# A decoder layer with routed experts: which engine waits for the last scatters, and how many buffers the third residual has

## The chip, the cores and the metric

The kernel runs on one core of a Trainium2 chip. The metric is the device time of one execution in microseconds. The kernel before took 197.84 us, the median of 3 runs (197.71 to 198.34). One more execution was profiled, and every time inside the kernel that is quoted here is from that one.

## What is computed

The input x has 8 sequences of 112 rows of 256 numbers; a context has 8 x 375 rows. The layer computes, in float32:

```
x = layernorm(x + causal_attention(x))          # 1
x = layernorm(x + cross_attention(context, x))  # 2
e = argmax(x @ gate_w.T + gate_b + expert_bias) # one of 8 experts for each row
h = relu(x @ w1[e] + b1[e])                     # 256 -> 1024
y = h @ w2[e] + b2[e]                           # 1024 -> 256
x = layernorm(x + y)                            # 3
```

## The kernel before

One program of five engine streams. SyncE (SP) issues loads and plain copies, GpSimd (POOL) issues the indirect transfers and the reciprocal square roots of the layer norms, ScalarE (ACT) does relu and copies, VectorE (DVE) the splitting of numbers in two halves, the sums and the layer norms, TensorE (PE) the products. Each stream is written out in order by hand, and the streams are tied by semaphores alone.

The two attentions go first, a sequence at a time. Then the rows are sorted to experts: a table gives for every tile of 128 rows which rows of x it gathers (`row_in`) and where its rows of the output go (`row_out`). There are at most COLS = 14 tiles. The first ALWAYS = 11 are always computed: one for each expert and three for experts with more than 128 rows. Tiles 11 to 13 stand in nested `If(i < used)` blocks at the end of each engine's stream (DVE lines 902 to 909, PE 1184 to 1192, ACT 593 to 600, POOL 434 to 441). In this execution there were 11 tiles, so each engine takes a branch past its blocks.

For tile i the last steps are these. PE does the second product into PSUM bank 4 + i % 2 and ends it with the bias (L1162, `y3_psum`). DVE `residual(i)` (L866 to L875) adds the gathered rows to it into `y3` (L873), takes the statistics of the rows (`ln_mean`, L640) and merges them (`ln_merge`, L647). POOL `rstd(3, i)` adds epsilon (L342) and takes the power -0.5 (L344). DVE `finish_rows(i)` (L877 to L881) normalises `y3` into `y3n[i % 2]` (L652) and signals `o_ready`. POOL `scatter(i)` (L409 to L415) waits for `o_ready` and writes the 128 rows to the output by an indirect DMA (L413), which counts up `scattered[i % 2]`.

In the loop over the 11 tiles, DVE does `residual(i - 2)` and `finish_rows(i - 2)` among the splitting work of tile i. After the loop it does `residual(9)`, `finish_rows(9)`, `residual(10)`, `finish_rows(10)` with nothing between (L899 to L901). `residual(i)` waits for `o_ready` of tile i - 1, since there is one `y3`:

```
if i:
    dve.wait_ge(s["o_ready"], i)
```

After tile 10, POOL waits for all scatters of the 11 tiles to have landed (L432, L433), then takes its branch past the tiles that may not run (L436). SP has had nothing to do since its last copy of expert weights (L328). At the end of the block each engine has a DRAIN, and then all five meet; the trace files these instructions under L63.

Of the kernel before, what the change touches and what calls it, by code (L numbers as in the profile page):

```python
# [28 lines left out]
ALU = mybir.AluOpType  # L29
# [3 lines left out]
P = 128  # L33
# [5 lines left out]
def decoder_layer(nc, x, ctx_in, w_qk, w_v, slope, wk, w_xv, bv, wq, bq, wo, bo,  # L39
                  gate_w, gate_b, expert_bias, w1, b1, w2, b2, out):  # L40
    B, S, D = x.shape
    SK = ctx_in.shape[1]
    E, _, F = w1.shape
    DC = D // P
    KC = 3
# [5 lines left out]
    COLS = E + SPILL  # L51
    ALWAYS = E + 3
    RING = 6
# [9 lines left out]
    with ExitStack() as stack:  # L63
# [3 lines left out]
        def sem(name):  # L67
            return stack.enter_context(nc.semaphore(name))
# [81 lines left out]
        room = Room()  # L150
# [21 lines left out]
        room = Room()  # L172
# [4 lines left out]
        xg = [room.take(P, D) for u in range(RING)]  # L177
        xgT_hi = [room.take(P, DC, P, dt=F16) for u in range(2)]
        xgT_lo = [room.take(P, DC, P, dt=BF16) for u in range(2)]
        y3 = room.take(P, D)  # L180
        y3n = [room.take(P, D) for u in range(2)]

        routing = Room()
# [3 lines left out]
        bank = [stack.enter_context(nc.psum_tensor(f"bank{n}", [P, 512], F32)) for n in range(8)]  # L187
# [23 lines left out]
        s = {n: sem(n) for n in names}  # L211
# [3 lines left out]
        def wait_quarter(e, i):  # L215

            e.wait_ge(quarter_sems[i % IN_FLIGHT], 16 * (i // IN_FLIGHT + 1))
# [3 lines left out]
        scattered = [s["scattered0"], s["scattered1"]]  # L221
# [16 lines left out]
        def raw(i, at, n):  # L238

            return w_all[:, (i + AHEAD) * QW + at:(i + AHEAD) * QW + at + n]  # L240
# [22 lines left out]
        @block.sync  # L263
        def _(sp):
            def load(name, dst, src):
                sp.dma_start(dst, src, allow_slow_non_contiguous=True).then_inc(s[name], 16)

            def load_weight(name, dst, src):
                load(name, dst, src.rearrange("(c p) e -> p c e", p=P))

            def load_ctx(b):
                if b >= CW:
                    sp.wait_ge(s["ccT_psum"], b - CW + 1)
                sp.dma_start(cw[b % CW].rearrange("p c d -> p (c d)"),
                             ctx_in[b].rearrange("(p c) d -> p (c d)", c=KC)).then_inc(c_in[b % CW], 16)

            def load_quarter(i):

                e, q = i // 4, i % 4
                if i >= IN_FLIGHT:  # L280
                    wait_quarter(sp, i - IN_FLIGHT)
                if i == 4 * E - 3:
                    sp.wait_ge(s["m_psum"], 1)
                if q < 2:
                    sp.dma_start(raw(i, 0, QW), w1[e, q * P:(q + 1) * P, :]).then_inc(quarter_sems[i % IN_FLIGHT], 16)
                else:
                    h = q - 2
                    src = w2[e, h * F // 2:(h + 1) * F // 2, :].rearrange("(c p) d -> p c d", p=P)
                    sp.dma_start(raw(i, 0, QW).rearrange("p (c d) -> p c d", d=D), src).then_inc(quarter_sems[i % IN_FLIGHT], 16)

            def store_x2(b):
                sp.wait_ge(s["x2_ready"], b + 1)
                sp.dma_start(x2_rows[b * S:(b + 1) * S, :], x2[b % 2][:, :]).then_inc(s[f"x2_stored{b % 2}"], 16)

            load("x0_in", x_all[:, 0, :], x[0])
            load("x_in0", x_all[:, 1:4, :], x[1:4].rearrange("b s d -> s b d"))
            load_weight("a_in", raw_wq, wq)
            load_weight("a_in", raw_wk, wk)
            load_quarter(0)
            load("x_in1", x_all[:, 4:B, :], x[4:B].rearrange("b s d -> s b d"))  # L300
            load_weight("m_in", raw_wo, wo)
            load_weight("m_in", raw_xv, w_xv)
            for i in range(1, 8):
                load_quarter(i)
            for b in range(CW):
                load_ctx(b)
            for i in range(8, 16):
                load_quarter(i)
            for n in range(B + 1):
                if n < B:  # L310
                    load_quarter(16 + 2 * n)
                    load_quarter(17 + 2 * n)
                if 1 <= n and n + CW - 1 < B:
                    load_ctx(n + CW - 1)
                if n >= 1:
                    store_x2(n - 1)


            sp.wait_ge(s["used_ready"], 2)
            sp.wait_ge(s["lo_ready"], QUARTERS)  # L320
            for k in range(ALWAYS - E):
                e = sp.value_load(spill_expert[0:1, k:k + 1], min_val=0, max_val=E - 1)
                if k == 2:
                    sp.wait_ge(s["h1_psum"], 1)
                    for copied in spill_in[:2]:
                        sp.wait_ge(copied, 16)
                to = (0 if k == 2 else 4 * E + 2 * k) * QW
                sp.dma_start(w_all[:, to:to + 2 * QW], w_all[:, bass.ds(e * 4 * QW, 2 * QW)]).then_inc(spill_in[k], 16)  # L328


        @block.gpsimd
        def _(pool):
# [76 lines left out]
            def scatter(i):  # L409

                pool.wait_ge(s["o_ready"], i + 1)
                waited(pool)
                pool.indirect_dma_start(out.rearrange("b s d -> (b s) d"),  # L413
                                        bass.IndirectOffsetOnAxis(ap=row_out[:, i:i + 1].bitcast(U32), axis=0),
                                        y3n[i % 2], None, bounds_check=last_row, oob_is_err=False).then_inc(scattered[i % 2], 16)  # L415
# [9 lines left out]
            for i in range(ALWAYS):  # L425
# [3 lines left out]
                    pool.wait_ge(s["y3_ready"], i + 1)  # L429
                    gather(i + RING)  # L430
                scatter(i)
            for u in range(2):  # L432
                pool.wait_ge(scattered[u], 16 * ((ALWAYS + 1 - u) // 2))  # L433
            with ExitStack() as deeper:
                for i in range(ALWAYS, COLS):
                    deeper.enter_context(pool.If(i < used))  # L436
# [166 lines left out]
        def _(dve):  # L603
# [32 lines left out]
            def ln_mean(n, y, rows, k):  # L636

                part = st[0:rows, 38 + 6 * n:44 + 6 * n]
                dve.wait_ge(s[f"y{n}_ready"], k + 1)
                dve.bn_stats(part, y).then_inc(s[f"y{n}_bn"], 1)  # L640

            def ln_merge(n, rows, k):

                part = st[0:rows, 38 + 6 * n:44 + 6 * n]
                dve.wait_ge(s[f"y{n}_bn"], k + 1)
                waited(dve)
                dve.bn_aggr(st[0:rows, 8 * n + 1:8 * n + 3], part).then_inc(s[f"y{n}_agg"], 1)  # L647

            def ln_apply(n, dst, y, rows, k):

                dve.wait_ge(s[f"y{n}_rstd"], k + 1)
                return dve.tensor_scalar(dst, y, st[0:rows, 8 * n + 1:8 * n + 2], st[0:rows, 8 * n + 2:8 * n + 3],  # L652
                                         ALU.subtract, ALU.mult)
# [97 lines left out]
            def do(ins, *after):  # L751

                order[0] += 1
                ins.then_inc(s["route2"], 1)
                return order[0]

            def need(n):
                dve.wait_ge(s["route2"], n)
# [86 lines left out]

            dve.wait_ge(s["table_psum"], 1)
            dve.tensor_copy(row_in[:, :], bank[7][:, 0:COLS]).then_inc(s["rows_in_ready"], 1)  # L847
            unused = y3[:, 0:COLS]
            need(do(dve.tensor_scalar(unused, bank[7][:, COLS:2 * COLS], -float(DROP), float(DROP), ALU.mult, ALU.add)))
            dve.tensor_tensor(row_out[:, :], bank[7][:, 0:COLS], unused, ALU.add).then_inc(s["rows_out_ready"], 1)  # L850
            split_lo(2)
# [13 lines left out]

            def residual(i):  # L866

                if i:
                    dve.wait_ge(s["o_ready"], i)
                else:  # L870
                    dve.wait_ge(s["rows_out_ready"], 1)
                dve.wait_ge(s["y3_psum"], i + 1)
                dve.tensor_tensor(y3, bank[4 + i % 2][:, 0:D], xg[i % RING], ALU.add).then_inc(s["y3_ready"], 1)  # L873
                ln_mean(3, y3, P, i)
                ln_merge(3, P, i)  # L875

            def finish_rows(i):  # L877

                if i >= 2:
                    dve.wait_ge(scattered[i % 2], 16 * (i // 2))  # L880
                ln_apply(3, y3n[i % 2], y3, P, i).then_inc(s["o_ready"], 1)  # L881

            dve.wait_ge(s["used_ready"], 2)
            used = dve.value_load(tiles_used[0:1, 0:1], min_val=E, max_val=COLS)
# [1 line left out]
            for i in range(ALWAYS):  # L886
                if i >= 2:
                    residual(i - 2)
                split_hidden(i, 0)
                if i >= 2:  # L890
                    finish_rows(i - 2)
                split_hidden(i, 1)
                if i + 1 < ALWAYS:
                    rows_lo(i + 1)
                split_hidden(i, 2)
                split_hidden(i, 3)
                if i < 6:
                    split_lo(1)
            for i in range(ALWAYS - 2, ALWAYS):  # L899
                residual(i)  # L900
                finish_rows(i)  # L901
# [314 lines left out]
```

## Time and profile before

| | |
|---|---|
| median of 3 runs | 197.84 us (197.71 to 198.34) |
| the profiled execution's own time | 194.94 us |
| its span, from the first to the last instruction | 193.1 us |
| mean granted TensorE clock | 0.953 |
| busy: PE, DVE, ACT, POOL | 83%, 67%, 51%, 37% of the span |

The profiled execution took 2.9 us less than the median of the others, and 1.84 us of its time lie outside its span. A name with a q behind it (POOLq) is that engine's sequencer: waits, branches and drains, in which the engine itself does not compute. "issue" is time for which the profile shows no wait.

### The profile page before, as it was taken

Reading aid. Unit: us, or ns where it says so; the run is one execution under the profiler, and the core shown is the slowest. Engines: PE = TensorE matmul, PEld = TensorE weight load, DVE = VectorE, ACT = ScalarE, POOL = GpSimd, SP = SyncE. Lnnn points to the kernel's source line nnn. Section 1 sums busy time; section 2 is a strip of 40 time slices with the busy share of each in tenths; the row PEclk is TensorE's granted clock in tenths of the full one; section 3 lists DMA queues with packets and bytes.
Section 4 is the critical chain, followed back from the end, with each engine's and each line's share of the span. In section 5 each row is a group of like instructions: output and inputs, shape, how many; then the busy total and the mean of one; then the engine's idle time right before and its main releaser. Section 6 shows DMA issues by size and latency. Waiting matters only on the chain.

```text
span 193.1 us, 4115 instructions
## 1 busy us (share of the span) xinstructions
PE 159.6 (83%) x1474; PEld 140.5 (73%) x1474; DVE 129.1 (67%) x344; ACT 99.4 (51%) x260; POOL 70.6 (37%) x112
## 2 busy tenths in 40 slices
PE   6699899986599888999984267899999999999900
PEld 6689777854488767888873266799998889999800
DVE  0215966778978786585654791898889888877630
ACT  2357476578478866776731604657553335543100
POOL 4481133465404511313331037306444654323340
PEclk9999999999979999999999558999999999999995
DMA  4999999389802784786370002201011257600000
GB/s 135 318 264 339 360 234 208 127 291 361 303 19 77 233 243 164 268 266 219 137 241 27 24 2 87 80 0 25 34 58 54 51 199 277 244 10 15 15 17 10
DMA packets 17350, 29.15 MB, mean 151 GB/s; under 512 B 1754, under 2 KB 13300, under 8 KB 16944
## 3 DMA queue, kind: packets, MB, share of 16 engines
q1 hardware_dynamic: 15280, 25.88, 42.4%
q0 software_dynamic: 1376, 2.45, 4.4%
q10 hardware_dynamic: 672, 0.52, 0.9%
q8 instruction: 14, 0.23, 0.5%
q14 instruction: 8, 0.07, 0.1%
HBM read 23.85 MB, written 2.37 MB: 136 GB/s over the span
## 4 chain that ended last, share of the span: by engine, by line
PE 33%; DVE 20%; DMA 6%; POOL 6%; issue 5%; ACT 2%; SPq 1%; DVEq 0%; POOLq 0%; ACTq 0%
PE bank L915 15%; DMA work<-in_ctx 5%; DVE w_all L667 4%; POOL st L344 4%; PE bank L1142 3%; DVE work L864 3%; PE bank L1144 3%; PE bank L1143 3%; DVE work L652 2%; DVE st L640 2%; PE bank L1159 2%; PE bank L1158 2%; PE bank L1160 2%; DMA work<-x_rows,row_in 2%; DVE work L862 2%
## 5 line engine op out<-in xcount | busy, mean ns | idle before, releaser
L667 DVE TENSOR_TENSOR w_all<-w_all 128x1024 bf16<-128x1024 f32 x32 | 38.3, 1217 | 0.0
L575 ACT ACTIVATE work<-bank,b1T 128x128 f32<-128x128 f32 x88 | 25.0, 370 | 25.1 <-PE bank L1144 25.1
L342 POOL TENSOR_TENSOR st<-st 112x1 f32<-112x1 f32 (+1 forms) x27 | 10.7, 397 | 65.9 <-DVE st L647 65.9
L447 ACT ACTIVATE w_all<-w_all 128x1024 f16<-128x1024 f32 x32 | 33.2, 1053 | 0.0
L1142 PE MATMUL bank<-work,w_all 128*128 128x128 f16 x176 | 30.1, 219 | 2.8 <-DVE work L857 2.8
L1143 PE MATMUL bank<-work,w_all 128*128 128x128 bf16 x176 | 30.1, 219 | 0.0
L1144 PE MATMUL bank<-work,w_all 128*128 128x128 f16 x176 | 30.0, 219 | 0.0
L447 ACT ACTIVATE work<-bank 128x224 f32<-128x224 f32 (+2 forms) x43 | 16.5, 386 | 23.1 <-PE bank L927 15.2
L1158 PE MATMUL bank<-w_all,work 128*128 128x256 f16 (+1 forms) x88 | 24.0, 273 | 0.0
L1159 PE MATMUL bank<-w_all,work 128*128 128x256 f16 (+1 forms) x88 | 24.0, 273 | 0.0
L1160 PE MATMUL bank<-w_all,work 128*128 128x256 bf16 (+1 forms) x88 | 24.0, 273 | 0.0
L344 POOL TENSOR_TENSOR st<-st 112x1 f32<-112x1 f32 (+1 forms) x27 | 21.3, 788 | 2.1
L915 PE MATMUL bank<-work 128*112 128x112 f32 (+2 forms) x72 | 16.3, 351 | 5.5 <-DVE work L831 3.7
L1142 PEld LDWEIGHTS bank<-work,w_all 128*128 128x128 f16 x176 | 17.2, 98 | 4.1 <-DVE work L857 4.1
L864 DVE TENSOR_TENSOR work<-work 128x256 bf16<-128x256 f32 x44 | 18.7, 425 | 1.5
L1143 PEld LDWEIGHTS bank<-work,w_all 128*128 128x128 f16 x176 | 17.2, 98 | 0.1
L1144 PEld LDWEIGHTS bank<-work,w_all 128*128 128x128 bf16 x176 | 17.2, 98 | 0.0
L406 POOL DMA_INDIRECT work<-x_rows,row_in x11 | 12.0, 1092 | 11.9 <-DVE row_in L847 9.5
L862 DVE CAST work<-work 128x256 f16<-128x256 f32 x44 | 12.8, 291 | 4.4 <-ACT work L575 4.3
L413 POOL DMA_INDIRECT out<-work,row_out x11 | 11.4, 1033 | 10.6 <-DVE work L652 9.0
L915 PEld LDWEIGHTS bank<-work 128*112 128x112 f32 (+1 forms) x72 | 9.1, 169 | 8.0 <-DVE work L831 3.8
L915 PE MATMUL bank<-pcT,work 125*128 125x112 f32 x96 | 13.4, 292 | 1.4 <-ACT pcT L447 1.4
(166 smaller groups left out, 320.0 us busy)
## 6 DMA issues: line engine op xcount, KB each, us to landing
w_all<-in_L_ffn_w SPq DMA_DIRECT2D x32, 512.0 KB, 9.8
w_all<-w_all SPq DMA_DIRECT2D x3, 1024.0 KB, 4.7
work<-in_ctx SPq DMA_DIRECT2D x8, 375.0 KB
x_rows<-x SPq DMA_DIRECT2D x8, 112.0 KB, 2.4
work<-in_x SPq DMA_DIRECT2D x1, 448.0 KB, 10.0
work<-in_x SPq DMA_DIRECT2D x1, 336.0 KB, 5.4
wqk_s<-in_L_attn_W_qk ACTq DMA_DIRECT2D x1, 256.0 KB, 3.7
w_all<-in_L_xattn_Wq SPq DMA_DIRECT2D x1, 256.0 KB, 6.0
```

The source lines that it names most:

```text
L344: pool.tensor_tensor(var, var, st[0:rows, 41:42], ALU.pow).then_inc(s[f"y{n}_rstd"], 1)
L447: return act.activation(dst, src, ACT.Copy, scale=scale)
L575: last = act.activation(hid[:, c * P:(c + 1) * P], bank[h][:, k * P:(k + 1) * P], ACT.Relu, bias=bias)
L667: dve.tensor_tensor(low(i // 4, i % 4, 0, QW), raw(i, 0, QW), high(i // 4, i % 4, 0, QW), ALU.subtract).then_inc(s["lo_ready"], 1)
L864: dve.tensor_tensor(hid_lo[i % 2][:, at], hid[:, at], hid_hi[i % 2][:, at], ALU.subtract).then_inc(s[f"lo{q}_ready"], 1)
L915: return pe.matmul(dst, lhsT, rhs, start=(k == 0), stop=(k == last))
L1142: pe.matmul(dst, his[d], x_hi[:, d, :], start=(d == 0), stop=False)
L1143: pe.matmul(dst, his[d], x_lo[:, d, :], start=False, stop=False)
L1144: last = pe.matmul(dst, los[d], x_hi[:, d, :], start=False, stop=(d == DC - 1))
L1158: pe.matmul(dst, hi, high(e, q, at, D), start=(c == 0), stop=False)
L1159: pe.matmul(dst, lo, high(e, q, at, D), start=False, stop=False)
L1160: pe.matmul(dst, hi, low(e, q, at, D), start=False, stop=False)
```

## The change

The wait for the scatters of the 11 tiles moves from POOL's stream, where it stood ahead of the branch, to the end of SP's stream. `y3` becomes two buffers, taken by i % 2, and `residual(i)` waits for `o_ready` of tile i - 2 instead of tile i - 1. The second buffer moves `y3n` up by 256 words in each partition.

```diff
-        y3 = room.take(P, D)
+        y3 = [room.take(P, D) for u in range(2)]
         y3n = [room.take(P, D) for u in range(2)]
...
@@ end of block.sync
                 sp.dma_start(w_all[:, to:to + 2 * QW], w_all[:, bass.ds(e * 4 * QW, 2 * QW)]).then_inc(spill_in[k], 16)
+            for u in range(2):
+                sp.wait_ge(scattered[u], 16 * ((ALWAYS + 1 - u) // 2))
...
@@ block.gpsimd
                 scatter(i)
-            for u in range(2):
-                pool.wait_ge(scattered[u], 16 * ((ALWAYS + 1 - u) // 2))
             with ExitStack() as deeper:
                 for i in range(ALWAYS, COLS):
                     deeper.enter_context(pool.If(i < used))
...
@@ block.vector
-            unused = y3[:, 0:COLS]
+            unused = y3[0][:, 0:COLS]
...
-                if i:
-                    dve.wait_ge(s["o_ready"], i)
+                if i >= 2:
+                    dve.wait_ge(s["o_ready"], i - 1)
                 else:
                     dve.wait_ge(s["rows_out_ready"], 1)
                 dve.wait_ge(s["y3_psum"], i + 1)
-                dve.tensor_tensor(y3, bank[4 + i % 2][:, 0:D], xg[i % RING], ALU.add).then_inc(s["y3_ready"], 1)
-                ln_mean(3, y3, P, i)
+                dve.tensor_tensor(y3[i % 2], bank[4 + i % 2][:, 0:D], xg[i % RING], ALU.add).then_inc(s["y3_ready"], 1)
+                ln_mean(3, y3[i % 2], P, i)
...
-                ln_apply(3, y3n[i % 2], y3, P, i).then_inc(s["o_ready"], 1)
+                ln_apply(3, y3n[i % 2], y3[i % 2], P, i).then_inc(s["o_ready"], 1)
```

## Rows read from the trace of the kernel before

**Rows 1.** The chain that ended last, in order of time: start, us, what.

```profile
182.57 0.58 POOL st L344
183.15 0.03 issue
183.18 0.02 DVEq L651
183.20 0.05 issue
183.25 0.42 DVE work L652
183.67 0.03 issue
183.69 0.02 POOLq L226
183.71 0.77 issue
184.48 1.02 POOL out L413
...
185.53 0.21 POOL st L342
...
186.48 0.43 DVE work L652
...
186.94 0.56 issue
187.50 0.02 POOLq L433
187.52 0.20 issue
187.71 1.02 POOL out L413
```

**Rows 2.** Instructions of L436, then of L63: count, ns min/median/max, first and last start.

```profile
L436 POOLq COMPARE_BRANCH  x1: 53/53/53, 190.0 to 190.0; - x1
...
L63 SPq DRAIN  x1: 384/384/384, 164.0 to 164.0; - x1
L63 ACTq DRAIN  x1: 629/629/629, 178.9 to 178.9; - x1
...
L63 DVEq DRAIN  x1: 214/214/214, 186.7 to 186.7; - x1
L63 POOLq DRAIN  x1: 2682/2682/2682, 190.2 to 190.2; - x1
```

**Rows 3.** Busy time by stretch: PE, PEld, DVE, ACT, POOL, granted clock, DMA share, GB/s.

```profile
188.74:190.00 1.26, 0.00 (x0) 0.00 (x0) 0.00 (x0) 0.00 (x0) 0.00 (x0) 0.51 0.12 37
190.20:192.90 2.70, 0.00 (x0) 0.00 (x0) 0.00 (x0) 0.00 (x0) 0.00 (x0) 0.50 0.00 0
```

**Rows 4.** DMA issues from 188 to 190 us: the last scatter, us from issue to landing.

```profile
out<-work,row_out POOLq DMA_INDIRECT x1, 2.3
```

**Rows 5.** Timeline of ACT from 178 us, its last row.

```profile
178.31 1.14 ACT L575 ACTIVATE work<-bank,b1T 128x128 f32<-128x128 f32 x4 [0.20 <-PE bank L1144]
```

**Rows 6.** SP's copies of weights by L328, and the time to their landing.

```profile
L328 SPq DMA_DIRECT2D w_all<-w_all x3: 515/515/619, 155.7 to 163.4; - x3
...
DMA to landing us min/median/max: 4.6/4.7/6.2
```

**Rows 7.** POOL's drain at the start of the program, filed under L1206.

```profile
L1206 POOLq DRAIN  x1: 171/171/171, 0.4 to 0.4; - x1
```

**Rows 8.** Timeline of DVE for tiles 9 and 10, idle time and its releaser in brackets.

```profile
181.01 0.42 DVE L873 TENSOR_TENSOR work<-bank,work 128x256 f32<-128x256 f32 x1 [0.32 <-PE bank L1162]
181.47 0.43 DVE L640 BATCH_NORM_STATS2 st<-work 128x6 f32<-128x256 f32 x1
182.04 0.18 DVE L647 BATCH_NORM_AGGREGATE st<-st 128x2 f32<-128x6 f32 x1
183.25 0.41 DVE L652 TENSOR_SCALAR work<-work,st 128x256 f32<-128x256 f32 x1 [1.02 <-POOL st L344]
184.09 0.42 DVE L873 TENSOR_TENSOR work<-bank,work 128x256 f32<-128x256 f32 x1 [0.43 <-DVE work L652]
...
185.12 0.18 DVE L647 BATCH_NORM_AGGREGATE st<-st 128x2 f32<-128x6 f32 x1
186.48 0.41 DVE L652 TENSOR_SCALAR work<-work,st 128x256 f32<-128x256 f32 x1 [1.18 <-POOL st L344]
```

**Rows 9.** Timeline of PE: the bias products that end tiles 9 and 10.

```profile
180.63 0.27 PE L1162 MATMUL bank<-b_rows,ones 128*128 x1
...
183.36 0.27 PE L1162 MATMUL bank<-b_rows,ones 128*128 x1
```

**Rows 10.** Timeline of POOL at the same place.

```profile
182.31 0.18 POOL L342 TENSOR_TENSOR st<-st 128x1 f32<-128x1 f32 x1 [1.76 <-DVE st L647]
...
185.53 0.20 POOL L342 TENSOR_TENSOR st<-st 128x1 f32<-128x1 f32 x1
```

**Rows 11.** The branches of PE, ACT and DVE past the tiles that did not run.

```profile
L1186 PEldq COMPARE_BRANCH  x1: 3928/3928/3928, 181.8 to 181.8; - x1
...
L595 ACTq COMPARE_BRANCH  x1: 54/54/54, 178.7 to 178.7; - x1
...
L904 DVEq COMPARE_BRANCH  x1: 72/72/72, 186.5 to 186.5; - x1
```

**Rows 12.** DMA queues from 180 to 194 us: packets, MB, share.

```profile
q8 instruction: 3, 0.05, 1.9%
```

## Prediction

> **What bounds the kernel now.** Over the whole span TensorE is the busiest engine, but the change touches only what comes when it has ended, so the view to start from is the chain that ended last, and of it the last ten microseconds [rows 1]. From 183.25 on it never goes through TensorE. It goes: the normalisation of tile 9 on DVE (L652), its scatter on POOL (L413, 184.48 to 185.50), the two small operations of tile 10 on POOL, L652 of tile 10, and the scatter of tile 10, which POOL has written out at 187.71 + 1.02 = 188.73. There the listed chain stops, and the span goes on to 193.1. So 4.4 us lie behind the last computing instruction, and the next views say what fills them.
>
> The last scatter lands 2.3 us after its issue [rows 4], at 187.71 + 2.3 = 190.0. POOL's branch, which carries the wait, is recorded at 190.0, and POOL's drain starts at 190.2 and takes 2.682 us, to 192.9 [rows 2]. The five engines then meet in the remaining 0.24 us. Everybody else has drained long before. In the 2.7 us of that drain no engine computes and no DMA moves a byte [rows 3]. So what ends the span is three things in a row on one engine: 1.27 us until the landing, 0.2 us of branch, 2.68 us of drain. The trace cannot say outright what the drain does.
>
> **Part one: the wait goes from POOL to SP.** It removes from POOL one wait record at 187.50 and one wait carried by the branch. No DMA is moved. With the waits gone, POOL's sequencer reaches the branch where it now reaches the first wait: 187.50, as it has handed the scatter over [rows 1]. The branch takes 0.05 and the drain begins 0.13 later, at about 187.7. It cannot be over before POOL has written out the scatter at 188.73. What it costs from there is the one term that the trace does not show. Its bounds:
>
> - Cheapest: the 2.682 us run in the sequencer beside the scatter's 1.02 us. The end would be 187.7 + 2.68 = 190.4.
> - Dearest without a new mechanism: the drain cannot get going until the scatter has landed, at 190.0, and then takes all of its 2.68. The end would be 192.7 instead of 192.9.
> - Between them: the 2.682 us are a fixed piece of work that starts once POOL's own instructions are finished. The end would be 188.73 + 0.03 + 2.68 = 191.44.
>
> I take the one between, for these rows. A drain in this trace ends when its engine's last instruction does: ACT's goes from 178.9 for 0.629, to 179.5, and ACT's last activation ends at 178.31 + 1.14 = 179.45 [rows 2, 5]; DVE's goes from 186.7 for 0.214, to 186.9, and L652 ends at 186.48 + 0.41 = 186.89 [rows 2, 8]. So a drain does stand behind the engine's own work, which speaks against the cheapest. And SP's drain, at 164.0 for 0.384, ends at 164.4, while the copy issued just before it, at 163.4, needs at least 4.6 us to land [rows 2, 6]. That drain did not wait for a transfer, which speaks against the dearest, though SP is not POOL and its transfers are of another kind. POOL's drain of 2.682 us began when there was nothing left to wait for: the engine idle for 1.5 us, the scatter landed, the DMA engines still [rows 2, 3]. So its length is not a wait for the scatter; it looks like a fixed cost of this engine, though one that it did not have at the start, before any transfer, when a drain took 0.171 [rows 7].
>
> SP gets the waits. Behind them on SP stands only its own drain. SP is released by the landing at 190.0, drains for at most its present 0.38, and is done by 190.4. Nobody waits for SP but the meeting of all five. That is 1.0 us ahead of POOL's 191.44, so the wait is hidden under POOL's drain; if POOL's drain were cheap, SP's 190.4 would be the end, the same bound as the cheapest case. The sum: 192.89 - 191.44 = 1.45 us less.
>
> **Part two: two buffers for y3.** In the loop `residual` waits for an `o_ready` that came a whole tile ago, so nothing changes there. What is left is one place, tile 10 after the loop. There L873 starts at 184.09, with 0.43 us of idle time put down to L652 of tile 9, just ahead of it [rows 8]. Without that wait, the next thing it needs is the bias product. For tile 9, L873 started 181.01 - 180.63 = 0.38 after L1162 started; for tile 10 that gives 183.36 + 0.38 = 183.74 [rows 8, 9]. So DVE would be up to 0.35 us earlier; the other end is 0, if the idle time has another cause than the wait. Either way the end gets nothing of it. What DVE hands on is the merged statistics, L647, done at 185.12 + 0.18 = 185.30. POOL takes L342 0.09 after L647 in tile 9 (182.04 + 0.18 = 182.22, then 182.31), so it could take it at 185.39, but it is writing out the scatter of tile 9 until 185.50 and takes it at 185.53 [rows 1, 8, 10]. The cover is that scatter, and the slack is already 0.14 us; 0.35 more lengthens the slack. If the cover were gone, so that POOL was free when L647 ended, DVE's 0.35 us would reach the end in full. I cost it at 0. The moved `y3n` and the two wait records added on SP are also costed at 0: SP is idle from 164.4 on.
>
> **The sum.** Against the profiled execution: 194.94 - 1.45 = 193.5 us (span 191.7). The median of the runs is 197.84, which is 2.9 us more than the profiled execution; the profile does not say where. Nothing in the change depends on that, so I take the same 1.45 off: 196.4 us. A measurement of this kernel can tell about 0.3% from no change, 0.6 us.
>
> **The rivals.**
>
> A, the forecast: fixed drain behind POOL's last instruction. 196.4 us. Chance 0.65.
>
> B, POOL's drain waits for its transfers. Then the change does not do what it says: the wait has only moved from an instruction that one can see into one that cannot be taken away. For it: a drain of 0.17 before any transfer and 2.68 at the end may mean that it looks at the transfers. Against it: SP's drain. The end is 192.7 or, with the branch taken early, 0.2 us less than now: 197.65 us, no change. Chance 0.17. A drain that looks at the transfers in turn and loses only part of the time would end between, near 192.2: 197.1 us, faster. Chance 0.06.
>
> C, the drain runs beside the scatter. The landing and SP's drain become the bound at 190.4: 2.45 us less, 195.4 us. Against it: the drains of ACT and DVE. Chance 0.06.
>
> D, slower: POOL's branch stalls. Of the four branches past the tiles that do not run, PE's took 3.928 us, while ACT's, DVE's and POOL's took 0.054, 0.072 and 0.053 [rows 2, 11]. POOL's is the only one that came after a long wait, 187.50 to 190.0, in which anything it needed could arrive unseen. If POOL's branch, now taken at 187.50, stalled as PE's did, it would end at 191.43, the drain would start at 191.56 and end at 194.24, 1.35 later than now: 199.2 us. It decides from a stall of about 2.5 us. In this stretch three packets of instructions are fetched [rows 12], so somebody does need code here. The Trainium skill, in "Runtime: NRT & Kernel Launch", section "Instruction fetch mechanics", states that a branch taken to a target outside the two pages that are held forces a fetch before execution goes on; the stall of PE agrees with it. Against D: the blocks that POOL skips are a few instructions for each tile, as are DVE's and ACT's, where PE skips 73 products for each (48 and 25 by the loops of L1137 and L1152); and DVE's branch came without any wait and did not stall. Chance 0.06.
>
> **How the numbers follow.** The likeliest is A, 196.4. Its own spread is small, 196.1 to 196.8, from the runs of before. The range reaches up to B with its spread, 197.8, and down to 195.8, halfway to C, which leaves out C and D: 0.12 with a little of B. Faster: A, C and the middle case, 0.65 + 0.06 + 0.06 = 0.77. Within 0.3%: 0.17. Slower: D, 0.06.
>
> **What would show it.** POOL's branch at about 187.5, its drain starting at 187.7 and ending at 191.4, so recorded with 3.7 us, longer than before though the span is shorter. A wait on SP released at 190.0 and a drain of SP behind it. On DVE, L873 of tile 10 at 183.74, and L342 on POOL still right behind the scatter. B is right if POOL's drain ends at 192.7. A branch on POOL of microseconds shows D. Now the last scatter starts 187.71 - 183.66 = 4.05 us after L652 of tile 9 has ended; part two is wrongly costed if that shrinks by more than 0.1.

## The result: 0.988 of the time by the comparison, 1.46 us less behind the last normalisation

In 22 runs of each, the changed kernel had a median of 195.98 us (192.2 to 199.81) and the kernel before one of 197.79 us (194.72 to 200.77). The ratio of the comparison is 0.988, with a 95% interval of 0.983 to 0.993. Applied to the 197.84 us of the start, that is 195.5 us, against 196.4 predicted and a range that ended at 195.8. The comparison keeps the fast runs, those within 1.5% of each kernel's fastest, and here one run of 192.2 us set the limit of the changed kernel at 195.1 us, where that of the kernel before is 197.6. The medians of all runs are 1.8 us apart.

The profiled execution took 193.56 us, with a span of 191.7 us, against 194.94 and 193.1: 1.4 us less. What follows are its rows for the block's end, POOL's branch first, then the drains (count, ns, start). POOL's lines ahead of the wait that moved stand two further down than before; its branch is still L436:

```profile
L436 POOLq COMPARE_BRANCH  x1: 53/53/53, 187.6 to 187.6; - x1
```

```profile
L63 DVEq DRAIN  x1: 214/214/214, 186.8 to 186.8; - x1
L63 POOLq DRAIN  x1: 3763/3763/3763, 187.7 to 187.7; - x1
L63 SPq COMPARE_BRANCH  x1: 33/33/33, 190.1 to 190.1; - x1
L63 SPq DRAIN  x1: 7/7/7, 190.2 to 190.2; - x1
```

These answer to [rows 2]. POOL's branch moved from 190.0 to 187.6, and its drain from 190.2 to 187.7. It is recorded longer, 3.763 us instead of 2.682, as it now begins while the last scatter is still being written out. SP carries the wait, on its own last branch, released at 190.1, and its drain takes 0.007 us. POOL's drain ends at 191.5, 0.24 us before the span does.

The timeline of DVE in the changed kernel, for tiles 9 and 10, answers to [rows 8]:

```profile
183.33 0.41 DVE L652 TENSOR_SCALAR work<-work,st 128x256 f32<-128x256 f32 x1 [1.02 <-POOL st L346]
184.17 0.42 DVE L873 TENSOR_TENSOR work<-bank,work 128x256 f32<-128x256 f32 x1 [0.43 <-DVE work L652]
184.63 0.43 DVE L640 BATCH_NORM_STATS2 st<-work 128x6 f32<-128x256 f32 x1
185.20 0.18 DVE L647 BATCH_NORM_AGGREGATE st<-st 128x2 f32<-128x6 f32 x1
186.56 0.41 DVE L652 TENSOR_SCALAR work<-work,st 128x256 f32<-128x256 f32 x1 [1.18 <-POOL st L346]
```

The 0.43 us ahead of L873 of tile 10 are still there. And the timeline of POOL beside it:

```profile
184.56 1.03 POOL L415 DMA_INDIRECT out<-work,row_out  x1 [1.34 <-DVE work L652]
185.61 0.20 POOL L344 TENSOR_TENSOR st<-st 128x1 f32<-128x1 f32 x1
...
187.79 1.02 POOL L415 DMA_INDIRECT out<-work,row_out  x1 [1.34 <-DVE work L652]
```

POOL takes L344 right behind the scatter of tile 9, as before [rows 10]. From here on one length serves for comparing kernels: from the start of L652 of tile 10 to the end of the span, called **the tail**. Before: 193.12 - 186.48 = 6.65 us. After: 191.74 - 186.56 = 5.18 us. So 1.46 us went in the tail, and all that comes ahead of it differs by 0.08 us. The tail starts behind tile 10's sum, so it cannot show what part two does. For that there is the prediction's own sign: the last scatter starts 187.79 - 183.74 = 4.05 us after L652 of tile 9 has ended, as before.

### The profile page after: what moved, and what is told of

Read it like the earlier page. It is cut to its first block, busy times and chain, and to the rows that moved or that the text cites. A ratio compares the mean times of both kernels' runs of the same rounds, so it can differ in the third digit from the quotient of the medians.

```text
span 191.7 us, 4116 instructions
## 1 busy us (share of the span) xinstructions
PE 159.9 (83%) x1474; PEld 140.7 (73%) x1474; DVE 129.1 (67%) x344; ACT 99.6 (52%) x260; POOL 70.5 (37%) x112
## 4 chain that ended last, share of the span: by engine, by line
PE 34%; DVE 20%; DMA 6%; issue 6%; POOL 5%; ACT 2%; SPq 1%; POOLq 1%; DVEq 0%; ACTq 0%
PE bank L915 15%; DMA work<-in_ctx 4%; DVE w_all L667 4%; POOL st L346 4%; PE bank L1142 3%; DVE work L864 3%; PE bank L1144 3%; PE bank L1143 3%; DVE work L652 2%; DVE st L640 2%; PE bank L1160 2%; PE bank L1159 2%; PE bank L1158 2%; DMA work<-x_rows,row_in 2%; DVE work L862 2%
## 5 line engine op out<-in xcount | busy, mean ns | idle before, releaser
L344 POOL TENSOR_TENSOR st<-st 112x1 f32<-112x1 f32 (+1 forms) x27 | 10.7, 396 | 66.4 <-DVE st L647 66.3
L864 DVE TENSOR_TENSOR work<-work 128x256 bf16<-128x256 f32 x44 | 18.7, 425 | 1.5
```

Source lines behind the costliest of these rows:

```text
L864: dve.tensor_tensor(hid_lo[i % 2][:, at], hid[:, at], hid_hi[i % 2][:, at], ALU.subtract).then_inc(s[f"lo{q}_ready"], 1)
```

## The experiments

Two theories were set against each other first. Theory 1 is the prediction's: the gain is POOL's drain starting earlier, and the rest of the 1.2% is scatter between executions. Theory 2: something else is faster by a further 0.9 us, which is what the ratio of 0.988 asks for. Theory B is rival B, that POOL's drain waits for its transfers.

### Where the gain sits, and how much a comparison scatters

`before_again` and `after_again` are the two kernels unchanged.

> The kernel before, unchanged, against itself: it shows what two equal programs differ by. Theory 1 (the whole gain is POOL's drain starting 1.45 us earlier; the rest of the measured 1.2% is scatter of the executions) expects a ratio within 1.000 +- 0.005, but a spread of single executions of 2 to 3%, which alone can make up a difference of 0.5%. Theory 2 (the change gives about 0.9 us more than the profile of one execution shows) expects a spread much below 1%, so that 1.2% cannot be scatter.

> The changed kernel once more. Theory 1: ratio 0.9926 (1.45 of 197.8 us) within the interval, POOL's drain from about 187.7 for 3.7 us, 1.4 us less between L652 of tile 10 and the end of the span than in the kernel before. Theory 2: ratio 0.988 again, and the tail still only 1.4 us shorter, so something ahead of the tail is shorter too.

`wait_on_sp` is the first part of the change alone, on the kernel before:

```diff
-            for u in range(2):
-                pool.wait_ge(scattered[u], 16 * ((ALWAYS + 1 - u) // 2))
...
+            for u in range(2):
+                sp.wait_ge(scattered[u], 16 * ((ALWAYS + 1 - u) // 2))
```

> The kernel before with the first part of the change alone: SP instead of POOL waits for the scatters, one y3. Theory 1: everything of the change, the end of the span 1.4 us nearer to L652 of tile 10, ratio about 0.9926. Theory 2: less than the whole change gives, by up to 0.9 us.

`two_y3` is the changed kernel with this part undone, so that only the second buffer of `y3` is left.

> The changed kernel with POOL waiting as before: the second part alone. Theory 1: no change, ratio 1.000 within the scatter, POOL's drain 2.68 us from 190.2. L873 of tile 10 starts 0.42 us behind the bias product's signal as in the kernel before. Theory 2: up to 0.9 us less than the kernel before.

Measured, with the tails from the profiles:

| kernel | tail, us | POOL's drain, us | ratio to the kernel before |
|---|---|---|---|
| before_again | 6.65 | 2.682 | median 196.4, of the kernel before beside it 196.9 |
| two_y3 | 6.64 | 2.682 | 1.000 (0.994 to 1.006) |
| after_again | 5.19 | 3.765 | 1.000 (0.992 to 1.008) |
| wait_on_sp | 5.18 | 3.765 | 0.989 (0.976 to 1.001) |

The tail is the same to 0.01 us wherever SP has the wait, and the same wherever POOL has it, whatever `y3` does. Part one is the whole gain of the tail. What part two could do lies ahead of it, between the first normalisation of the loop and the last. These are L652 of tile 0 in the kernel before, and L652 of tiles 0 and 10 in `two_y3`:

```profile
132.27 0.46 DVE L652 TENSOR_SCALAR work<-work,st 128x256 f32<-128x256 f32 x1 [0.47 <-POOL st L344]
```

```profile
136.18 0.46 DVE L652 TENSOR_SCALAR work<-work,st 128x256 f32<-128x256 f32 x1 [0.47 <-POOL st L344]
...
190.41 0.41 DVE L652 TENSOR_SCALAR work<-work,st 128x256 f32<-128x256 f32 x1 [1.17 <-POOL st L344]
```

From tile 0 to tile 10 the kernel before takes 186.48 - 132.27 = 54.21 us, `two_y3` 190.41 - 136.18 = 54.23, and the changed kernel 186.56 - 132.33 = 54.23. So part two gives nothing there either.

The ratios are another matter: the same changed kernel that had 0.988 now has 1.000. What differs between executions lies ahead of L652 of tile 0: it starts at 132.3 us in the kernel before and at 136.2 in `two_y3`. The granted clock of `two_y3`, in 40 slices of its page, is

```profile
PEclk9999988999969999999999657999999999999995
```

with a dip in the sixth and seventh slices (24 to 34 us) that the page of the changed kernel does not have:

```profile
PEclk9999999999969999999999657999999999999997
```

The mean granted clock of `two_y3` is 0.91 from 24 to 29 us and 0.75 from 29 to 34, so a part of it was granted 1.2 instead of 2.4 GHz. Which executions get such a stretch isn't settled by any edit here, and it isn't the whole difference. `after_third` is the changed kernel once more:

> The changed kernel once more, for the size of the change alone: the end 5.19 us after L652 of tile 10 starts (kernel before: 6.64), and the median 1.45 us under that of the kernel before, give or take 1 us for the spread of single executions.

Its tail was 5.18 us again, and its page has the dip too, but L652 of tile 0 starts at 133.6 in it and not at 136.2. Its ratio was 1.004 (0.999 to 1.009). That interval and the first one (0.983 to 0.993) are of the same pair of kernels and do not meet, so such an interval is narrower than what the comparison really scatters by. In the three sets that hold both kernels, the medians of all runs are 1.8, 1.3 and 0.2 us apart, always to the good of the changed kernel. Together, its 46 runs have a median of 195.8 us and the 63 of the kernel before one of 197.0: 1.2 us less. Drawing the runs anew with replacement gives 0.25 to 2.4 less, which holds the 1.46 us of the tails but cannot confirm them. No profile shows a gain outside the tail, as Theory 2 would need; a small difference ahead of tile 0, under what these repeats can tell, is not excluded.

### What POOL's drain does

`no_pool_drain` and `before_no_drain` are the changed kernel and the kernel before with one argument added. It leaves out POOL's drain at the end of the block; all transfers of POOL are waited for by semaphores all the same.

```diff
-        block = stack.enter_context(nc.Block())
+        block = stack.enter_context(nc.Block(no_gpsimd_drain=True))
```

> The changed kernel without a drain of POOL at the end of the block. Theory 1 (what ends the changed kernel is POOL's drain of 2.69 us behind its last instruction): the end comes right behind SP's wait for the last scatter, about 190.3 in the changed kernel's times, so 3.75 us after L652 of tile 10 starts instead of 5.19, 1.2 to 1.4 us off the whole time, ratio about 0.986 against the kernel before. Theory B (POOL's drain is a wait for its transfers): the same end to within 0.2 us, since somebody waits for the scatters anyway, would need the drain to cost nothing of its own; then 5.0 us or more after L652.

> The kernel before, POOL still waiting for the scatters, without a drain of POOL at the end of the block. If POOL's drain is all that the change hides, this has nothing of it left to hide: the end comes about 0.3 us behind the landing, 3.9 to 4.3 us after L652 of tile 10 starts, against 4.25 for the changed kernel without the drain, 5.19 for the changed kernel and 6.64 for the kernel before. If the wait on POOL costs something besides the drain, it is over 4.5 us.

The tails are 4.25 and 3.93 us, the ratios 0.994 (0.988 to 1.000), where 0.986 was expected, and 0.989 (0.978 to 0.999). Without the drain, POOL's own wait costs nothing: the drain was all that the change hid. The first tail is 0.5 us over what was expected. These rows of its trace show 0.3 us of it:

```profile
L63 ACTq EVENT_SEMAPHORE  x2: 17/17/17, 179.3 to 190.2; - x2
...
L63 SPq EVENT_SEMAPHORE  x2: 17/17/17, 190.0 to 190.5; - x2
```

The other engines pass the meeting at 190.2, and SP, which came last, only at 190.5. The cause of that is open, as is the rest.

`drain_probe` puts more drains where POOL is idle, on the changed kernel:

```diff
             load("b2_raw_in", b2_raw[:, :], b2)
+            pool.drain()
+            pool.drain()
             pool.memset(b2_rows[:, :].bitcast(F32), 0.0).then_inc(s["b2_zeroed"], 1)
+            pool.drain()
...
             for i in range(RING):
                 gather(i)
+            pool.drain()
+            pool.drain()
```

> The changed kernel with five more drains on POOL where POOL is idle: two in a row behind its plain loads, one behind the memset that follows, two in a row right behind the six first gathers. Theory 1, fixed cost of 2.68 us behind POOL's work: each of the five shows 2.7 us plus what is left of the instruction ahead, the one behind the gathers ends 2.7 us after the last gather is written out and not at its landing, 3.4 us after issue. If the cost is of transfers issued since the drain before, the second of two in a row is short (under 0.3 us). If it is a wait for landings, the first after the loads takes some 5 to 7 us and the second nothing.

The rows of its drains in order, each by its line:

```profile
L385 POOLq DRAIN  x1: 6923/6923/6923, 10.9 to 10.9; - x1
...
L386 POOLq DRAIN  x1: 47/47/47, 17.9 to 17.9; - x1
...
L388 POOLq DRAIN  x1: 1034/1034/1034, 18.0 to 18.0; - x1
...
L427 POOLq DRAIN  x1: 8272/8272/8272, 117.9 to 117.9; - x1
...
L428 POOLq DRAIN  x1: 41/41/41, 126.2 to 126.2; - x1
...
L63 POOLq DRAIN  x1: 3044/3044/3044, 189.1 to 189.1; - x1
```

And the last of the eight loads ahead of the first drain, by POOL's timeline (the last two in one row) and by the DMA issues:

```profile
11.54 1.09 POOL L358 DMA_DIRECT2D b_raw<-in_L_ffn_b  x2
18.00 0.96 POOL L387 MEMSET b_rows<- 128x1024 f32 x1 [5.37 <-issue]
```

```profile
b_raw<-in_L_ffn_b POOLq DMA_DIRECT2D x1, 8.0 KB, 5.4
```

This fells the fixed cost. The second drain of each pair takes 0.04 us, and the one behind the memset ends 0.07 us behind it (18.96, then 19.03): where no transfer was issued since the last drain, it costs at most 0.07 us. The first one ends at 10.94 + 6.92 = 17.86, which is 5.2 us behind POOL's last instruction but 0.37 us behind the landing of the last load, at 12.1 + 5.4 = 17.5. So POOL's drain does wait for transfers. The one behind the gathers agrees: the last gather starts at 122.98, is written out at 124.04 and lands 2.8 us after its start, at 125.8; the drain ends at 117.93 + 8.27 = 126.20, 2.2 us behind the writing and 0.38 behind the landing, and a fixed cost would have given 2.7 behind the writing. And the last drain, with 16 transfers since the drain ahead of it instead of 32, ends 1.97 us behind POOL's last instruction instead of 2.69.

`long_last` adds one large transfer behind the last scatter, which SP waits for too:

```diff
                 scatter(i)
+            pool.dma_start(aside[:, :], x2_rows[:, :]).then_inc(s["aside_done"], 16)
```

> The changed kernel with one more transfer of POOL's behind the last scatter: 0.9 MB from one scratch tensor in DRAM to another, which SP waits for too. It lands several us after it is issued. Theory 1: POOL's drain ends 2.7 us after POOL has written out that transfer, whether it has landed or not; SP's wait then ends the span. Theory B: POOL's drain lasts until the landing, with or without 1.4 to 2.7 us behind it.

By POOL's timeline, the DMA issues and the drain's row:

```profile
190.36 0.59 POOL L436 DMA_DIRECT2D aside<-x_rows  x1
```

```profile
aside<-x_rows POOLq DMA_DIRECT2D x1, 896.0 KB, 4.8
```

```profile
L63 POOLq DRAIN  x1: 6808/6808/6808, 189.8 to 189.8; - x1
```

The drain ends at 189.75 + 6.81 = 196.56, 5.6 us behind POOL's last instruction and 1.40 us behind the landing at 190.36 + 4.80 = 195.16. Theory B's condition holds, with a rest behind it.

That gave a new theory, by transfers: POOL's drain has about 0.044 us of work for each transfer since the drain before behind the last landing (1.42 us for 32 in the changed kernel), and about 0.040 us for each ahead of that, which starts when POOL's last instruction is done and can run beside the landing (2.682 / 32 - 0.044). POOL issues 10 plain transfers, 11 gathers and 11 scatters, 32 in all, unless an edit adds some. Two more kernels were made to fell the theory. `before_early_drain` puts one drain behind the first gathers of the kernel before, which leaves 16 transfers, all landed, for the last; `more_transfers` gives the changed kernel 16 more:

```diff
# before_early_drain
             for i in range(RING):
                 gather(i)
+            pool.drain()
# more_transfers
             for i in range(RING):
                 gather(i)
+            for k in range(16):
+                pool.dma_start(aside[k:k + 1, :], x2_rows[k:k + 1, :]).then_inc(s["aside_done"], 16)
```

> The kernel before with one more drain of POOL right behind the six first gathers, where POOL is idle. It leaves 16 of POOL's 32 transfers for the last drain, all landed when it starts. Fixed cost (the prediction's reading): the last drain takes 2.68 us as before. Cost by transfers since the drain before, 0.040 us each in a first pass and 0.044 us each behind the last landing: 16 x 0.084 = 1.34 us, and the end comes 5.3 us after L652 of tile 10 starts instead of 6.64.

> The changed kernel with 16 more small transfers of POOL's behind the first gathers (one row each from one DRAM tensor to another; SP waits for them too), landed long before the end: 48 transfers for the last drain. Fixed cost behind POOL's last instruction: the drain ends 2.69 us behind the last scatter's writing, as now. Only a wait for the landing and a fixed rest: 1.42 us behind the landing. By transfers: 48 x 0.084 = 4.0 us behind the last scatter's writing, 1.3 us later than now, and more than 2.1 us behind the landing.

The early drain of the first and its last, then the last drain of the second with POOL's last scatter:

```profile
L422 POOLq DRAIN  x1: 8595/8595/8595, 117.6 to 117.6; - x1
```

```profile
L63 POOLq DRAIN  x1: 1364/1364/1364, 191.3 to 191.3; - x1
```

```profile
L63 POOLq DRAIN  x1: 5077/5077/5077, 190.2 to 190.2; - x1
```

```profile
190.24 1.03 POOL L417 DMA_INDIRECT out<-work,row_out  x1 [1.34 <-DVE work L656]
```

1.364 us against 1.34 expected and 2.68 for a fixed cost; the tail is 5.33 us, so an early drain in an idle place takes 1.3 us off the kernel before without moving any wait. The second drain ends at 190.19 + 5.08 = 195.27, 4.00 us behind the last scatter's writing at 191.27, as expected by transfers, and not 2.69. The 16 transfers added move 1 KB each, so what counts is the number of transfers. `before_early_drain` and `more_transfers` were forecast by the theory; the other rows were there before it. Together, in us:

| kernel | transfers | end behind POOL's last instruction | end behind the last landing | by transfers |
|---|---|---|---|---|
| before | 32 | (had been idle) 2.68 in all | | 32 x 0.084 = 2.69 |
| before_early_drain, last | 16 | (had been idle) 1.36 in all | | 16 x 0.084 = 1.34 |
| before_early_drain, early | 16 | 2.52 | 0.71 | landing + 0.70 |
| after | 32 | 2.69 | 1.42 | 2.69 and 1.41 |
| drain_probe, first | 8 | 5.2 | 0.37 | landing + 0.35 |
| drain_probe, behind the gathers | 8 | 2.2 | 0.38 | landing + 0.35 |
| drain_probe, last | 16 | 1.97 | 0.70 | landing + 0.70 |
| long_last | 33 | 5.6 | 1.40 | landing + 1.45 |
| more_transfers | 48 | 4.00 | 2.73 | 48 x 0.084 = 4.03 |

So this is where the 1.46 us come from. Before, POOL waited for the landing, then took 0.2 us to its branch and drain, and only then had the drain's 2.68 us. Now the drain begins ahead of the landing, its first half is done when the last scatter lands, and 1.42 us are left: 0.2 + 2.68 - 1.42 = 1.46.

### The 0.43 us on DVE

`early_wait` puts DVE's wait for `o_ready` of tile 8 ahead of L652 of tile 9, so that `residual(10)` waits for the product alone:

```diff
             for i in range(ALWAYS - 2, ALWAYS):
                 residual(i)        # without the wait for o_ready at i == ALWAYS - 1
+                if i == ALWAYS - 2:
+                    dve.wait_ge(s["o_ready"], i)
                 finish_rows(i)
```

> The changed kernel with DVE's wait for o_ready of tile 8 put ahead of L652 of tile 9, so that L873 of tile 10 waits for the bias product alone. If a wait on a semaphore that L652 has just counted up is what delays L873 of tile 10 by 0.42 us behind the signal of the product, the delay falls to the 0.07 us of tile 9. If it is something else between L652 and L873, it stays 0.42 us. Either way POOL takes L344 of tile 10 right behind the scatter of tile 9, and the end of the span stays 5.19 us after L652 of tile 10.

The bias product and the sum of tile 10, which are L1166 and L875 in this kernel, by the timelines of PE and DVE:

```profile
186.47 0.27 PE L1166 MATMUL bank<-b_rows,ones 128*128 x1
```

```profile
186.38 0.41 DVE L652 TENSOR_SCALAR work<-work,st 128x256 f32<-128x256 f32 x1 [1.05 <-POOL st L346]
186.78 0.42 DVE L875 TENSOR_TENSOR work<-bank,work 128x256 f32<-128x256 f32 x1
```

The sum starts 0.31 us behind the start of the bias product, where it took 183.36 to 184.09, 0.73 us, before. So the delay hangs on the second wait, and the changed kernel has it too (its sum starts 0.43 us behind L652), though there the wait had been met a whole tile earlier. Two waits in a row are not enough for it, nor an instruction of DVE just ahead. Tile 7 of the kernel before has both, with L864 in the place of L652; by the timelines of PE and DVE:

```profile
169.59 0.27 PE L1162 MATMUL bank<-b_rows,ones 128*128 128x256 bf16 x1
```

```profile
169.45 0.43 DVE L864 TENSOR_TENSOR work<-work 128x256 bf16<-128x256 f32 x1
169.97 0.42 DVE L873 TENSOR_TENSOR work<-bank,work 128x256 f32<-128x256 f32 x1
```

There the sum starts 0.38 us behind the start of the product. L864 does not count up `o_ready`, and L652 does. POOL's side of `early_wait`, from its timeline, where the two rows are the scatter of tile 9 and the first operation of tile 10:

```profile
187.62 1.02 POOL L415 DMA_INDIRECT out<-work,row_out  x1 [1.37 <-DVE work L652]
188.67 0.20 POOL L344 TENSOR_TENSOR st<-st 128x1 f32<-128x1 f32 x1
```

Nothing of it reaches the end. From L652 of tile 9 to that of tile 10 it is 189.62 - 186.38 = 3.24 us, as 186.48 - 183.25 = 3.23 before, and the tail is 5.19 us.

## Why the number was near and the range too narrow

- **What ends the span** was read rightly: landing, branch and POOL's drain, in a row on one engine. The branch (187.6 for 187.5), the drain's start (187.7) and its end (191.5 for 191.4) came as forecast, and the tail shrank by 1.46 us where 1.45 was worked out. The size is right by luck, as the next point says.
- **The step that failed in its reasoning** is the bound between the two ends, "a fixed piece of work that starts once POOL's own instructions are finished", and the dismissal of rival B from SP's drain. SP is no guide to POOL: POOL's drain waits for the landing of its transfers and has some 0.084 us of work for each of them since the drain before. The 2.69 us came out as forecast for a reason that the trace of before could not show: the last scatter lands 1.27 us behind its writing, and the first half of the work for 32 transfers takes 32 x 0.040 = 1.28 us. The landing ended just as that half did. With another number of transfers or a slower landing the forecast would have been wrong: by 0.7 us in `drain_probe`, 1.3 in `more_transfers`, 2.9 in `long_last`. The prediction had the observation in hand, 0.171 us at the start against 2.682 at the end, and noted it for rival B. B had the mechanism, a drain that waits for its transfers, but not its price: it put all of the 2.68 us behind the landing, where only 1.42 are. What the runs show is nearest to the middle case (a part of the time behind the landing), which had a chance of 0.06 and a price 0.7 us too high.
- **The step that failed in the number** is the range, which ended at 195.8 where 195.5 was measured. The prediction took the spread of its case A from the three runs shown (0.6 us) and held that a measurement can tell 0.3%. In fact the executions of one kernel in one set spread over 4 to 8 us, 2 to 4%, and comparisons of the same pair gave 0.988, 1.000 and 1.004. The unknown cost of the drain bounded the range; the measurement should have widened it by about 1 us on both sides. The 0.9 us between 195.5 and 196.4 are no more than that scatter, and say nothing against the 1.45 us.
- **Part two** was costed at 0, and is 0 by `two_y3`. One of its signs did not come: L873 of tile 10 started at 184.17, not at 183.74. The prediction reckoned "without that wait", but the change only lowers the number waited for, and the wait with its 0.43 us stays. The 0.35 us are there once it is out of the way, as `early_wait` shows, and the cover that was named, POOL writing out the scatter of tile 9, hides them even then.
- **Rival C** did not happen, as POOL's last instruction and the landing both hold the drain. **Rival D** did not either: POOL's branch took 0.053 us in the changed kernel, and 0.057 at most in the others. What the Trainium skill states of fetches in "Runtime: NRT & Kernel Launch", section "Instruction fetch mechanics", therefore changed nothing here; no run shows a stall of this branch on POOL.

## What to carry to other kernels

Look at what ends the span behind the last computing instruction, and put a wait for transfers on an engine that has nothing slow behind it. If GpSimd issues many transfers, count them: its drain at the end costs by their number. One drain in an idle stretch earlier takes nearly as much off the tail as moving the wait did (1.3 us in `before_early_drain`), and together with the moved wait it leaves a tail of 4.46 us (`drain_probe`). No drain at the end, where semaphores cover every transfer, takes off more: 2.7 us in `before_no_drain`, the shortest tail with 3.93 us. For a gain under 1% on a kernel whose runs spread by 3%, compare a stretch of the traces, and trust a ratio only when it repeats.

## What the runs showed of the hardware

- POOL's drain: 0.04 us where no transfer was issued since the last one and POOL was idle, about 0.084 us for each where all have landed (2.682 for 32, 1.364 for 16), and never over before the last landing. Whether it really goes over the transfers twice is only inferred from the table above.
- SP's drain took 0.384 us right behind its last copy and 0.007 us when it had long been issued; it did not wait for the landing.
- On DVE, an instruction with a wait behind another wait started 0.35 to 0.42 us late where the instruction just ahead counts up the semaphore of the second wait (tile 10), even if the value had been reached long before, and not late where another instruction stood ahead (tile 7). Why is open.
- A scatter of 128 rows of 1 KB took 2.3 us from issue to landing at the end of the kernel, and up to 5.8 us in the loop. In "DMA: Bandwidth & Descriptors", section "Anatomy of one DMA — SWDGE (gpsimd) path", the Trainium skill puts the fixed part of such a transfer at about 2.0 us, most of it the receipt of the write. The 2.3 us at the end agree with that; the 5.8 us in the loop are far over it, and no run shows why.
